# Mixed inputs of three projections formed by VectorE from the fifth chunk on

### Which function is being tuned?

```python
prev_x = jnp.pad(x, ((0, 0), (1, 0), (0, 0)))[:, :-1, :]
k_in = x * mix_k + prev_x * (1.0 - mix_k)
v_in = x * mix_v + prev_x * (1.0 - mix_v)
r_in = x * mix_r + prev_x * (1.0 - mix_r)
key = jnp.einsum('btc,dc->btd', k_in, wk)
value = jnp.einsum('btc,dc->btd', v_in, wv)
receptance = jax.nn.sigmoid(jnp.einsum('btc,dc->btd', r_in, wr))
rwkv = receptance * _wkv_scan(key, value, time_decay, time_first)
x = x + jnp.einsum('btc,dc->btd', rwkv, wo)
# then x = x + cross_attention(layernorm(x)); x = x + experts(layernorm(x))
```

### What was edited?

From the fifth chunk on (`BLENDED = 4`), VectorE forms the three blended inputs in a new tile `xm`, doubled: first the difference of token and token before, then for keys, values and receptances the difference times the mix plus the token before, the last of them over the difference itself. Each projection of these chunks is then one product with the plain weight. ScalarE waits for the blends instead of the projections before it fills `xT1` anew. The first four chunks are as before. The orders of all engines are new; the tables are cut here to the rows that the blend concerns. A step's entry number i in a row is chunk i (for `blend`, four entries a chunk, and None where a chunk has none).

```diff
-MIXING_PARTS = {"exponent": 4, "exp": 4, "numerator": 2, "inverse": 4}
+BLENDED = 4
+MIXING_PARTS = {"blend": 4, "exponent": 4, "exp": 4, "numerator": 2, "inverse": 4}
...
     "tensor": {
-        "turn0": (0, 5, 10, 18, 23, 39, 86, 388),
-        "key": (1, 9, 14, 22, 74, 268, 339, 399),
-        "value": (2, 8, 11, 28, 83, 304, 363, 417),
-        "receptance": (3, 16, 17, 29, 75, 311, 348, 411),
+        "turn0": (1, 6, 12, 22, 24, 31, 92, 386),
+        "key": (2, 9, 18, 25, 74, 268, 337, 399),
+        "value": (3, 13, 14, 28, 85, 304, 367, 414),
+        "receptance": (4, 19, 20, 26, 73, 311, 357, 412),
...
     "vector": {
+        "blend": (None, None, None, None, None, None, None, None, None, None, None, None, None, None, None, None, 55,
+            56, 61, 72, 80, 81, 88, 103, 134, 136, 137, 176, 326, 327, 332, 340),
...
+        xm_2 = sb("xm", [P, 2, 3, NC])
...
+        blended = sem("blended")
...
                     if g >= 2:
-                        for name in ("key", "value", "receptance"):
-                            wait_full(act, (name, g - 2))
+                        if g - 2 >= BLENDED:
+                            act.wait_ge(blended, 3 * (g - 1 - BLENDED))
+                        else:
+                            for name in ("key", "value", "receptance"):
+                                wait_full(act, (name, g - 2))
...
+            def blend(st):
+                _, g, i = st
+                if g < BLENDED:
+                    return
+                n = npad(g)
+                x, xm = xT1_2[:, g % 2, 0:n], xm_2[:, g % 2, :, 0:ctok(g)]
+                d = by_batch(xm[:, 2, :])
+                if i == 0:
+                    wait_moved(dve, ("turn", 0, g, None))
+                    if g >= BLENDED + 2:
+                        wait_full(dve, ("receptance", g - 2))
+                    done(st, v.tensor_tensor(d, now(x), before(x), ALU.subtract))
+                else:
+                    after(("blend", g, 0))
+                    if i < 3 and g >= BLENDED + 2:
+                        wait_full(dve, (("key", "value")[i - 1], g - 2))
+                    v.scalar_tensor_tensor(by_batch(xm[:, i - 1, :]), d, cols[:, 1 + i:2 + i], before(x),
+                                           ALU.mult, ALU.add).then_inc(blended, 1)
...
             def project(st, i):
                 g = st[1]
+                if g >= BLENDED:
+                    pe.wait_ge(blended, 3 * (g - BLENDED) + i + 1)
+                    wait_bank(pe, st)
+                    fill_done(mm(shared_bank(st)[:, 0:ctok(g)], part(("wkT", "wvT", "wrT")[i]), xm_2[:, g % 2, i, 0:ctok(g)],
+                                 start=True, stop=True), st)
+                    return
                 wait_moved(pe, ("turn", 0, g, None))
                 wait_bank(pe, st)
                 dst, src = by_batch(shared_bank(st)[:, 0:ctok(g)]), xT1_2[:, g % 2, 0:npad(g)]
                 mm(dst, w_now[:, i, :], now(src), start=True, stop=False)
                 fill_done(mm(dst, w_before[:, i, :], before(src), start=False, stop=True), st)
```

More of the change, by code:

```diff
@@ L120 @@
     "sync": {
[L121 to L127, removed]
+        "replicate": (0, 1, 2, 11, 12, 13, 20, 36, 38, 40, 50, 55, 61, 62, 64, 66),
@@ L128 @@
+        "load": (3, 5, 8, 9, 15, 17, 18, 21, 22, 23, 25, 30, 31, 32, 33, 37),
+        "keys": (4, 7, 19, 28, 34, 39, 44, 48, 51, 56, 57, 60, 68, 72, 73, 80),
+        "stack": (6, 10, 24, 29, 35, 43, 45, 49, 52, 58, 59, 63, 69, 74, 75, 82),
+        "query": (14, 26, 41, 46, 53, 65, 70, 78),
+        "ask": (16, 27, 42, 47, 54, 67, 71, 79),
+        "store": (76, 77, 81, 83, 84),
     },
     "gpsimd": {
-        "stats0": (0, 1, 2, 3, 6, 9, 16, 17),
-        "exponent": (None, 4, None, None, None, 8, None, None, None, 15, None, None, None, 22, None, None, None, 30,
-            None, None, None, 97, None, None, None, 121, None, None, None, 134, None, None),
@@ L133 @@
[L133 to L137, removed]
[5 rows of a table removed]
+        "stats0": (0, 1, 2, 3, 4, 9, 21, 22),
+        "exponent": (None, 5, None, None, None, 7, None, None, None, 12, None, None, None, 17, None, None, None, 30,
+            None, None, None, 98, None, None, None, 122, None, None, None, 137, None, None),
@@ L143 @@
+        "denominator": (6, 14, 19, 29, 74, 109, 129, 146),
+        "split": (8, 10, 13, 15, 16, 18, 20, 23, 25, 26, 34, 44, 46, 51, 60, 70),
+        "stats1": (11, 24, 47, 67, 94, 126, 144, 156),
+        "stats2": (27, 28, 55, 56, 80, 88, 104, 106, 123, 139, 150, 155, 179, 189, 192, 195),
+        "hidden": (31, 32, 33, 35, 36, 37, 38, 39, 40, 42, 43, 45, 48, 49, 50, 52, 53, 54, 57, 58, 59, 61, 62, 63,
[5 rows of a table added]
             202, 203, 204, 205, 206, 208, 209, 210, 211, 212, 213, 214, 215, 216, 217, 218, 219, 220, 221, 222, 223,
@@ L144 @@
             224, 225, 226, 227, 228),
-        "support": (41, 77, 115, 164, 207),
+        "support": (41, 73, 115, 165, 207),
     },
     "scalar": {
[L148 to L166, removed]
@@ L167 @@
-        "hidden": (76, 77, 81, 82, 84, 85, 88, 89, 98, 99, 106, 113, 118, 120, 126, 132, 134, 135, 136, 142, 144,
[7 rows of a table removed]
-        "down": (90, 91, 92, 93, 102, 103, 104, 105, 128, 129, 130, 131, 138, 139, 140, 141, 149, 150, 151, 152, 157,
[5 rows of a table removed]
+        "turn0": (0, 6, 13, 27, 31, 37, 85, 336),
+        "key": (1, 11, 18, 32, 69, 239, 292, 345),
+        "value": (2, 14, 15, 35, 82, 265, 314, 358),
+        "exp": (3, 4, 7, 8, 19, 20, 23, 24, 29, 30, 39, 40, 41, 42, 70, 71, 79, 80, 122, 124, 259, 264, 266, 273,
+            326, 327, 337, 338, 355, 363, 381, 382),
@@ new lines @@
+        "receptance": (5, 21, 25, 36, 68, 270, 308, 356),
+        "keys": (9, 10, 16, 57, 75, 113, 123, 209, 222, 278, 282, 322, 364, 408, 415, 454),
+        "split": (12, 17, 22, 33, 34, 38, 46, 52, 56, 65, 74, 107, 111, 121, 143, 162),
+        "turn1": (26, 64, 132, 192, 244, 340, 390, 430),
+        "query": (28, 66, 137, 196, 249, 342, 393, 435),
+        "scores": (43, 44, 45, 50, 51, 53, 58, 59, 91, 94, 97, 98, 109, 110, 114, 115, 166, 167, 174, 175, 179, 181,
+            191, 194, 223, 224, 233, 234, 243, 247, 250, 252, 283, 293, 294, 295, 306, 313, 319, 320, 366, 367, 372,
+            374, 384, 385, 394, 395, 418, 419, 429, 433, 443, 444, 458, 459, 468, 470, 481, 482, 496, 498, 507, 508),
@@ new lines @@
+        "turn_probs": (47, 48, 49, 54, 55, 60, 61, 62, 93, 99, 100, 108, 112, 116, 118, 119, 172, 173, 177, 178, 183,
+            184, 195, 199, 229, 230, 241, 242, 246, 251, 254, 260, 286, 296, 297, 298, 309, 321, 325, 335, 369, 371,
+            376, 383, 387, 388, 400, 401, 421, 428, 432, 442, 445, 457, 466, 467, 473, 474, 484, 491, 504, 505, 512,
+            513),
+        "turn_heads": (63, 67, 130, 134, 186, 210, 261, 267, 310, 350, 389, 406, 460, 494, 509, 518),
+        "turn2": (72, 73, 145, 146, 206, 221, 271, 280, 329, 373, 404, 414, 490, 515, 517, 523),
@@ L181 @@
+        "hidden": (76, 77, 78, 81, 83, 84, 90, 92, 95, 96, 105, 106, 117, 120, 125, 131, 133, 135, 136, 142, 144,
[7 rows of a table added]
+        "down": (86, 87, 88, 89, 101, 102, 103, 104, 126, 127, 128, 129, 138, 139, 140, 141, 149, 150, 151, 152, 157,
[5 rows of a table added]
             526, 527, 535, 536, 537, 538, 543, 544, 545, 546, 551, 552, 553, 554, 558, 559, 560, 561, 567, 568, 569,
@@ L201 @@
-        "probs_v": (49, 52, 53, 59, 64, 65, 67, 69, 111, 112, 117, 118, 126, 131, 134, 136, 195, 196, 202, 207, 216,
-            217, 230, 232, 274, 275, 286, 291, 296, 300, 301, 302, 341, 342, 353, 354, 378, 387, 389, 390, 434, 439,
-            448, 452, 458, 459, 464, 468, 505, 515, 516, 529, 538, 545, 556, 561, 580, 581, 582, 596, 605, 606, 611,
-            612),
-        "turn_heads": (66, 72, 135, 141, 210, 237, 298, 305, 360, 402, 457, 473, 548, 585, 602, 614),
-        "attended": (70, 73, 139, 149, 214, 243, 303, 310, 369, 407, 462, 477, 553, 591, 607, 616),
@@ L207 @@
-        "turn2": (76, 77, 162, 163, 233, 254, 312, 325, 375, 432, 470, 485, 571, 603, 613, 621),
-        "hidden": (80, 81, 85, 87, 91, 93, 96, 99, 102, 104, 115, 120, 121, 129, 138, 142, 143, 148, 151, 155, 156,
[7 rows of a table removed]
-        "router": (84, 168, 332, 493, 625),
-        "down": (89, 90, 97, 98, 105, 106, 107, 108, 124, 125, 128, 137, 146, 147, 150, 153, 157, 158, 159, 165, 171,
[7 rows of a table removed]
-        "gated": (140, 145, 154, 167, 170, 209, 225, 229, 244, 271, 294, 315, 334, 350, 356, 366, 380, 393, 405, 425,
-            442, 465, 487, 506, 524, 531, 558, 566, 578, 617, 620, 627, 643, 652, 666, 670, 687, 690, 691, 696),
+        "warm": (0, 5, 10, 11, 16, 27, 29, 30, 32, 35, 36, 42, 44, 54, 58, 59, 60, 77, 78, 83),
@@ new lines @@
+        "turn0": (1, 6, 12, 22, 24, 31, 92, 386),
+        "key": (2, 9, 18, 25, 74, 268, 337, 399),
+        "value": (3, 13, 14, 28, 85, 304, 367, 414),
+        "receptance": (4, 19, 20, 26, 73, 311, 357, 412),
```

(95 more changed lines are left out.)

### What did one profiled run look like?

The page is one execution under the profiler, slowest core; times in us unless marked ns, Lnnn a source line. Parts: engine busy times, 40 slices in busy tenths (PEclk is TensorE's granted clock), DMA queues, the critical chain, the costliest instruction groups (busy, mean ns, idle before and its releaser), DMA issues.

```text
span 358.1 us, 7150 instructions
## 1 busy us (share of the span) xinstructions
PE 328.9 (92%) x2040; PEld 285.6 (80%) x2040; DVE 266.4 (74%) x766; ACT 283.4 (79%) x650; POOL 250.3 (70%) x296
## 2 busy tenths in 40 slices
PE   0776698998999999999999999999999999999994
PEld 0554596898889989998888889888888887888873
DVE  6999999999898887789679786797546425776213
ACT  1443486998999998898979987698798994999991
POOL 2576675867987664666887766777566583998892
PEclk9999999999999999999999999999999999999999
DMA  6637544406611231431026202231230000000000
GB/s 208 161 91 179 159 139 128 132 5 163 160 32 25 96 77 46 108 79 16 1 62 162 55 11 89 67 71 49 73 90 2 0 2 0 30 2 1 1 2 29
DMA packets 32937, 25.10 MB, mean 70 GB/s; under 512 B 23073, under 2 KB 27649, under 8 KB 32898
## 3 DMA queue, kind: packets, MB, share of 16 engines
q1 hardware_dynamic: 32898, 24.64, 25.9%
HBM read 18.22 MB, written 6.41 MB: 69 GB/s over the span
## 4 chain that ended last, share of the span: by engine, by line
PE 71%; DVE 17%; issue 4%; DMA 3%; POOL 2%; ACT 1%; SPq 1%; DVEq 0%; POOLq 0%
PE bank_z L1325 8%; PE bank_y L1340 8%; PE bank_y L1342 7%; PE bank_z L1327 7%; PE bank_y L1341 7%; PE bank_z L1326 7%; PE bank_o L1277 5%; PE bank_m L1260 4%; PE bank_m L1353 4%; PE bank_s L1251 2%; DVE xn_mix L920 2%; PE bank_o L1281 2%; PE bank_m L1204 1%; PE bank_m L1205 1%; DMA pk<-pack 1%
## 5 line engine op out<-in xcount | busy, mean ns | idle before, releaser
L619 POOL TENSOR_TENSOR hid_lo<-hid,hid_hi 128x512 fp32r<-128x512 f32 (+1 forms) x160 | 172.3, 1086 | 60.9 <-ACT hid L816 55.4
L812 ACT ACTIVATE hid_hi<-bank_z,pk 128x512 fp32r<-128x512 f32 (+1 forms) x160 | 96.8, 605 | 13.9 <-PE bank_z L1327 8.1
L816 ACT ACTIVATE hid<-bank_z,pk 128x512 f32<-128x512 f32 (+1 forms) x160 | 96.7, 604 | 0.3
L1340 PE MATMUL bank_y<-hid_hi,w_lo 128*128 128x512 f32 (+1 forms) x160 | 62.5, 390 | 0.0
L1325 PE MATMUL bank_z<-x_hi,w_lo 128*128 128x512 f32 (+1 forms) x160 | 61.7, 386 | 0.6 <-DVE x_lo L931 0.4
L1168 DVE SCALAR_TENSOR_TENSOR resid<-bank_m,gates,resid 128x128 f32<-128x128 f32 x128 | 36.5, 342 | 33.0 <-PE bank_m L1353 32.8
L1327 PE MATMUL bank_z<-x_hi,w_hi 128*128 128x512 f32 (+1 forms) x160 | 55.9, 349 | 0.0
L1341 PE MATMUL bank_y<-hid_hi,w_hi 128*128 128x512 f32 (+1 forms) x160 | 55.8, 349 | 0.0
L1342 PE MATMUL bank_y<-hid_lo,w_hi 128*128 128x512 f32 (+1 forms) x160 | 55.8, 349 | 0.0
L1326 PE MATMUL bank_z<-x_lo,w_hi 128*128 128x512 f32 (+1 forms) x160 | 55.8, 349 | 0.0
L1070 DVE TENSOR_REDUCE smax<-bank_s 128x4 f32<-128x308 f32 x64 | 29.7, 468 | 8.3 <-PE bank_s L1251 8.1
(11 more groups left out here) (125 smaller groups left out, 651.9 us busy)
## 6 DMA issues: line engine op xcount, KB each, us to landing
k_stack<-k_spill SPq DMA_DIRECT2D x16, 308.0 KB, 3.8
w_raw<-w SPq DMA_DIRECT2D x16, 256.0 KB, 3.0
q_stack<-q_spill SPq DMA_DIRECT2D x8, 384.0 KB, 3.3
k_stack<-k_spill SPq DMA_DIRECT2D x16, 154.0 KB, 3.8
q_spill<-q_parts SPq DMA_DIRECT2D x8, 256.0 KB, 2.1
k_spill<-k_parts SPq DMA_DIRECT2D x64, 19.2 KB, 1.8
resid<-x SPq DMA_DIRECT2D x8, 128.0 KB, 4.3
q_spill<-q_parts SPq DMA_DIRECT2D x8, 128.0 KB, 2.0
```

Source lines behind the costliest of these rows:

```text
L619: nc.gpsimd.tensor_tensor(hid_lo[:, i % HIDS, 0:n], hid[:, i % HS, 0:n], hid_hi[:, i % HIDS, 0:n].bitcast(F32), ALU.subtract).then_inc(hid ...
L812: nc.scalar.activation(hid_hi[:, i % HIDS, 0:n], z, ACT.Relu, bias=bias)
L816: nc.scalar.activation(hid[:, i % HS, 0:n], z, ACT.Relu, bias=bias).then_inc(hid_ready, 1)
L1340: mm(y, w2_lo[:, at], hi, start=(s % FT == 0), stop=False)
```

### How long did it take before?

| what | value |
|---|---|
| time, median of 3 runs (lowest to highest) | 359.47 us (358.74 to 359.59) |
| the profiled execution's own time, and its span | 359.92 us, 358.1 us |
| granted clock of TensorE | 0.999 |
| TensorE matmuls (PE) busy | 328.9 us, 92% |
| VectorE (DVE) busy | 266.4 us, 74% |
| ScalarE (ACT) busy | 283.4 us, 79% |
| GpSimd (POOL) busy | 250.3 us, 70% |
| chain that ended last, shares | PE 71%, DVE 17%, issue 4%, DMA 3%, POOL 2%, ACT 1% |
| matmul records of line 1204, and of line 1205 | 48 and 48, for 24 projections; first 9.4 us, last 199.6 us |

### Faster or slower?

New time over old: 1.0206, so slower.

| | before | after |
|---|---|---|
| time, median (lowest to highest) | 358.9 us (357.99 to 359.59) | 366.25 us (365.29 to 368.04) |
| ratio, with its 95% interval | 1 | 1.0206 (1.0189 to 1.0222) |
| profiled execution: time, span | 359.92, 358.1 us | 367.37, 365.6 us |
| granted clock of TensorE over the span | 0.999 | 0.974 |

The change costs 7.4 us. The forecast was 357.3 us. First the page of the changed kernel: busy time, share of the span and instructions.

What follows compares the result with a forecast made beforehand. It took VectorE as the limit before about 90 us and TensorE as the bound late in the span. 359.5 - 7.2 (products) + 4.5 (blends) = 356.8, set at 357.3 us as three early products save little; range 353.0 to 361.5.

Steps and rivals of the forecast that it cites:

- The new orders can shift a microsecond either way.: All engines' new step orders: a microsecond of shift in either direction, with no term in the sum.
- TensorE for the bound late in the span: TensorE, busy 40.00 of 40 us from 160 to 200 us, limits there; nine removed products, 5.4 us, lie after 120 us.
- The size of a product, 0.60 us: Projections of the last four chunks: one 256-column fp32 product takes 0.60 us of TensorE, the twelve removed 7.2 us.
- the blends of all but the last chunk fall into the front: VectorE before about 90 us, with hardly 5% to spare: chunks 4 to 6 are blended there, the last chunk late and hidden.
- no projection would wait for its blend: Waits of new blends before the projections should not show, as the inputs lie turned long before; no time counted.
- A difference took 0.42 us, as forecast from its like: Added VectorE operations on 128x256: difference about 0.42 us, product with addition 0.50 to 0.69, 2.2 us a chunk, 8.9 in all.
- three chunks, 6.6 us: Blends of chunks 4 to 6 on VectorE before about 90 us: of 6.6 us about 4.5 should delay the front.
- strongest way to the other side: All 6.6 us of blending in the front, TensorE stalled another 2 us by attention, only 5.4 us back: 362.5 us.

### Why was the prediction wrong?

The forecast was 357.3 us, faster; the change made the kernel slower, 366.25 against 358.9 us, a ratio of 1.0206 (1.0189 to 1.0222). The main cause is the new orders. With the new orders and no blend at all the kernel took 365.04 us against 358.66, ratio 1.0162 (1.0124 to 1.0201), which is 5.8 us; the blends on top of them add little more. The two costs do not add up, though: the blends in nearly the old orders cost more than the whole change (below), so 5.8 us is what the orders cost by themselves and not a share of 7.4. Point by point:

- "The new orders can shift a microsecond either way." This step failed: the forecast gave the orders no term in its sum and no reason for the microsecond, and they cost 5.8 us (1.62% of 358.66), which by itself turns a gain of 2.2 us into a loss. With the first 64 us in the order of before and the rest new, the kernel still took 364.43 us against 358.95; whether that is the new orders behind 64 us or the seam between the two orders stays open. About half of the 5.8 us is VectorE held up by GpSimd: with GpSimd's 128x512 subtractions cut to 128x8, the new orders and those of before were 2.9 us apart instead of 5.8. Up to the first product of the experts' hidden layer VectorE was busy 59.3 us in the new orders without blends and 57.0 us before; with the light subtractions it was busy 53.6 us in both. For the other half no single step was found; up to that product it shows as idle time of VectorE.
- The forecast took TensorE for the bound late in the span, so that what leaves it comes back. This step failed too. The profile had TensorE busy 40.00 of 40 us from 160 to 200 us, but that busy time counts each product until its modelled end. With only the last three chunks blended and the old orders kept, six products fewer between 130 and 174 us, 2.6 us by their spacing, lowered TensorE's busy time from 120 to 180 us by 0.9 us, and the products behind them started 0.8 us earlier for it; the kernel took 361.19 us against 358.66, in part for a badly placed last blend. In the changed kernel about 1.4 us came back of the ten products, 4.3 us, that lie behind the first hidden one: against the new orders alone the blends made that first one later by 3.4 us and the last one by 2.0. In the changed kernel with TensorE's waits filled these were 2.0 and 0.4 us. These amounts are of the size by which two executions differ; that nothing near the whole saving came back is what the runs show. The Trainium skill (Perfetto Trace Analysis, section on the summary of the profiler window per engine type) says that TensorE's end times are estimated by the profiler and not observed; the traces here agree, with products that last 0.60 us in the profile and start 0.43 us apart.
- The size of a product, 0.60 us from the busy time of a line, was too large. In the trace of the kernel before, products that follow each other start 0.43 us apart (26.86, 27.29, 27.72 us), so twelve are 5.2 us and not 7.2:

```profile
26.86 0.60 PE L1205 MATMUL bank_m<-xT,w_before 128*128 128x256 f32 x2
27.29 0.59 PE L1204 MATMUL bank_m<-xT,w_now 128*128 128x256 f32 x2
27.72 0.59 PE L1205 MATMUL bank_m<-xT,w_before 128*128 128x256 f32 x2
```

- The forecast had the blends of all but the last chunk fall into the front, where VectorE is full, and delay it by 4.5 us. The mechanism held. So did the step that no projection would wait for its blend. A difference took 0.42 us, as forecast from its like, a product with addition 0.47 us undisturbed and 0.62 on average in the front. Eight such steps, 4.5 us, stand ahead of the first hidden product, and it came 3.4 us later with them than with the new orders alone. The forecast counted three chunks, 6.6 us, and took about 4.5 us of them as delay; that the steps of the two chunks that do stand ahead of that product sum to 4.5 us as well is luck. Put into the old orders at or near the same neighbours, the blends cost 12.3 us (370.99 against 358.66 us), more than all their VectorE time, 9.0 us in the changed kernel. They made the first hidden product 5.7 us late; at the last chunk's blend, which stood earlier than in the changed kernel, VectorE waited 2.6 us for its input, and the lateness grew from 7.3 to 10.9 us. What the rest comes from was not separated.
- The forecast's strongest way to the other side, all 6.6 us of blending in the front, 2 us of TensorE stalled by a late row of the attention, and 5.4 us back, sums to 362.7 us and not to the 362.5 that it states. It had the direction right, a front held up and TensorE stalled behind it (before 50 us TensorE waited 4.5 us for rows of the attention in the changed kernel), expected too much back, and left the orders out.

What was suspected and is not the main cause: after waits of 2.2 and 2.1 us of TensorE near 30 us and 2.7 us near 46 us, its granted clock fell to 0.50, which is 1.2 GHz, and was 0.66 and 0.80 on average from 30 to 50 us. With filling products in these waits the clock stayed at 1.00 and the kernel took 365.56 us, a ratio of 1.0204 (1.0157 to 1.0252), the same as without them within the intervals; the first hidden product came 1.4 us earlier.

On the blocked VectorE operations: the product of a pair of SBUF tiles that took 0.40 us took 1.49 us when a GpSimd subtraction of 1.31 us had begun 0.1 us before it. The Trainium skill (SBUF — State Buffer, section on SBUF's two separate sides) states this as an exclusive lock: a VectorE operation with two SBUF inputs and a GpSimd operation that reads SBUF take turns for a whole instruction each. The trace agrees.

### What carries over to other kernels?

Where all engines run in fixed orders, judge a change with new orders in two parts, the operations and the orders, and run the orders alone first: here they cost 5.8 us, with nothing else changed. The parts need not add up: the blends in nearly the old orders cost 12.3 us, and both together 7.4. A matrix engine that the page shows as 100% busy isn't thereby the bound; look at the spacing of its starts, and at whether a few products fewer would let anything start earlier. Before work is put on VectorE or its steps are moved, look at which GpSimd operations run at those times, as a subtraction of 128x512 here stretched VectorE operations by 1.0 to 1.2 us. The profile counts that time as busy time of VectorE, so compare an operation with the shortest of its own line.

### What did the runs show of the hardware?

- One VectorE operation with two SBUF inputs can take more than three times as long beside a GpSimd subtraction of 128x512 (1.49 for 0.40 us; 1.81 us for a scan that takes 0.66). With these subtractions cut to 128x8 the kernel before is 3.5 us faster (355.44 against 358.95 us), though GpSimd is busy only 70% of its span. The held-up time is booked as busy: with the same 766 instructions VectorE was busy 266.4 us in the old orders and 272.8 us in the new ones.
- TensorE's granted clock at half for a large part of 32 to 54 us changed the time by less than the intervals can show (ratio 1.0206 with it, 1.0204 with the waits filled and the clock at 1.00). VectorE was busy 9.80 of 10 us from 40 to 50 us; that it set the pace there is the likely reason and was not tested by itself.
